# Gate and up products by Strassen's seven block products instead of eight

### What is the reference?

```python
def _gemma_mlp(x, gate_w, up_w, down_w):
    g = jnp.einsum('bsh,hi->bsi', x, gate_w)
    u = jnp.einsum('bsh,hi->bsi', x, up_w)
    return jnp.einsum('bsi,ih->bsh', jax.nn.gelu(g, approximate=True) * u, down_w)
...
x = x + _L0_cond_ref(...)    # base weight plus LoRA, mixed by cond
x = x + _L1_cond_ref(...)    # masked weights, mixed by cond
x = x + _L2_cond_ref(...)    # shared _gemma_mlp, and top 2 of 8 experts weighted
x = x + _L3_cond_ref(...)    # silu(x wu^T + bu) * (x wg^T + bg), times wd^T, plus bd
```

### Which lines change?

The gate and up weights of a unit, with the two halves of the features, are a 2x2 block matrix (A11, A12 for gate; A21, A22 for up). The tokens are another: features by chunks (B11, B21 for chunk 0; B12, B22 for chunk 1). The change computes the four result blocks by Strassen's method in Winograd's form. Seven block products replace eight, so a unit takes 7 x 3 = 21 matmuls for gate and up where it took 24, and the down product keeps its 12: 33 per unit for 36.

The sums of weight blocks S1 to S4 are made by GpSimd for two units at a time (128x256 each), and their high and low parts by ScalarE, GpSimd and VectorE. The sums of token blocks T1 to T4 are made once per batch and layer. Four products are chained in one PSUM bank (M1, M1+M6, +M7, +M4), and three states of this bank are copied to SBUF by ScalarE between the products (`snap`). VectorE adds the second bank (M2, then M5, then M5+M3) to these copies (`add_up`). The activation then reads SBUF, and chunk 0 takes its up value from the bank, chunk 1 from SBUF. Units alternate between two pairs of banks, and TensorE interleaves unit j with the rest of units j-1 and j-2. All loops are written out as straight code. The load of the second quarter of shared weights and some buffers of the setup are moved, since they share memory.

```diff
+W_A11, W_A12, W_A22, W_S1, W_S2, W_S3, W_S4 = range(7)
+X_B11, X_B21, X_B22, X_T1, X_T2, X_T3, X_T4 = range(7)
...
+        xs_hi = sb("xs_hi", [P, B, 7, MOVE], F32R)
+        xs_lo = sb("xs_lo", [P, B, 7, MOVE], F32R)
+        t_f = sb("t_f", [P, 4, MOVE])
...
+        work = sb("work", [P, 2, 3, MOVE])
...
+        s_f = sb("s_f", [P, 4, GW])
+        gu_hi = sb("gu_hi", [P, 2, 7, GW], F32R)
+        gu_lo = sb("gu_lo", [P, 2, 7, GW], F32R)
...
+        def acc(m, c):
+            return banks[2 * m + c]
+        def x_bank(j):
+            return banks[4 + 2 * (j % 2)]
+        def y_bank(j):
+            return banks[5 + 2 * (j % 2)]
...
+            def s_sums(n):
+                slot, c0 = raw_group(n)
+                a11, a12, a21, a22 = (raw_gu[:, slot, a, k, c0:c0 + GW] for a in range(2) for k in range(KD))
+                await_raw_gu(pool, n)
...
+                nc.gpsimd.tensor_tensor(s_f[:, 0, :], a21, a22, ALU.add).then_inc(s_sum, 1)
+                nc.gpsimd.tensor_tensor(s_f[:, 2, :], a11, a21, ALU.subtract).then_inc(s_sum, 1)
+                pool.wait_ge(s_sum, 4 * n + 1)
+                nc.gpsimd.tensor_tensor(s_f[:, 1, :], s_f[:, 0, :], a11, ALU.subtract).then_inc(s_sum, 1)
+                pool.wait_ge(s_sum, 4 * n + 3)
+                nc.gpsimd.tensor_tensor(s_f[:, 3, :], a12, s_f[:, 1, :], ALU.subtract).then_inc(s_sum, 1)
...
+                nc.gpsimd.tensor_tensor(t_f[:, i, :], in0, in1, ALU.subtract).then_inc(t_sum[i], 1)
...
+            for j in range(NU):
+                n = j // 2
+                if j % 2 == 0:
+                    if j + 2 < NU:
+                        s_sums(n + 1)
+                    if n:
+                        d_low(n)
+                elif j + 1 < NU:
+                    a_low(n + 1)
+                    s_low(n + 1)
...
+            def snap(j, i, made, count, home_free, freed, done):
+                act.wait_ge(made, count)
+                if freed >= 1:
+                    act.wait_ge(home_free, freed)
+                nc.scalar.activation(work[:, j % 2, i, :], x_bank(j)[:, :], ACT.Copy).then_inc(done, 1)
...
+            for j in range(NU + 1):
+                n = j // 2
+                if j < NU:
+                    snap(j, 0, m1_mm, j + 1, hlo_ok[0], j - 1, s1_ok)
...
+                    if j % 2 == 0 and j + 2 < NU:
+                        a_high(n + 1)
+                    if j != UNIT0[2]:
+                        gate(j, 0, c11_ok)
+                if j >= 1:
+                    h_high(j - 1, 0)
+                if j < NU:
+                    snap(j, 1, m6_mm, j + 1, hlo_ok[1], j - 1, u2_ok)
...
+                if j % 2 == 0:
+                    if j + 2 < NU:
+                        a22_high(n + 1)
+                    if 0 < j < NU:
+                        d_high(n)
+                elif j + 1 < NU:
+                    s_high(n + 1, 0)
+                if j >= 1:
+                    gate(j - 1, 1, c12_ok)
+                if j == UNIT0[2]:
+                    gate(j, 0, c11_ok)
+                if j % 2 and j + 1 < NU:
+                    s_high(n + 1, 1)
...
+                if j < NU:
+                    snap(j, 2, m7_mm, j + 1, h_ok[1], j - 1, u3_ok)
+                if j >= 1:
+                    h_high(j - 1, 1)
...
+            def product(j, bank, wi, xi, made, start, stop):
+                b = seg_of(j) % B
+                slot, u = (j // 2) % 2, j % 2
+                if first_unit(j) or j - 1 in UNIT0[:4]:
+                    pe.wait_ge(xs_hi_ok[xi], seg_of(j) + 1)
+                for i, (wt, y) in enumerate(((gu_hi, xs_hi), (gu_lo, xs_hi), (gu_hi, xs_lo))):
+                    if i == 2 and first_unit(j):
+                        pe.wait_ge(xs_lo_ok[xi], seg_of(j) + 1)
+                    mm = nc.tensor.matmul(bank[:, :], wt[:, slot, wi, u * P:(u + 1) * P], y[:, b, xi, :],
+                                          start=start and i == 0, stop=stop and i == 2, skip_group_check=True)
+                mm.then_inc(made, 1)
...
-            def gate_up(s, slot, b, c, weights_lo=None, tokens_lo=None):
-                for a, bank, free, made in ((0, act_ps, g_ok, act_mm), (1, lin_ps, h_ok, lin_mm)):
...
-                    n = 0
-                    for w, y in ((gu_hi, x_hi), (gu_lo, x_hi), (gu_hi, x_lo)):
...
-                        for k in range(KD):
-                            mm = nc.tensor.matmul(bank[:, :], w[:, slot, a * KD + k, :], y[:, k, tokens(b, c)],
-                                                  start=(n == 0), stop=(n == 3 * KD - 1))
-                            n += 1
-                    mm.then_inc(made, 1)
...
+            for j in range(NU + 1):
+                n = j // 2
+                if j < NU:
+                    if j >= 2:
+                        pe.wait_ge(h_ok[0], j - 1)
+                    else:
+                        pe.wait_ge(xt_lo, (CH + j + 1) * KD)
+                    if j % 2 == 0:
+                        pe.wait_ge(guhi_ok, 4 * n + 4)
+                        pe.wait_ge(gulo_ok, 3 * n + 3)
+                        pe.wait_ge(guls_ok, n + 1)
+                    product(j, x_bank(j), W_A11, X_B11, m1_mm, True, False)
+                    if j >= 2:
+                        pe.wait_ge(c12_ok, j - 1)
+                    product(j, y_bank(j), W_A12, X_B21, m2_mm, True, True)
+                if j < CH:
+                    x2(1, j)
+                if j >= 1:
+                    pe.wait_ge(u3_ok, j)
+                    product(j - 1, x_bank(j - 1), W_A22, X_T4, m4_mm, False, True)
+                if j < NU:
+                    pe.wait_ge(s1_ok, j + 1)
+                    product(j, x_bank(j), W_S2, X_T2, m6_mm, False, False)
+                if j >= 2:
+                    down(j - 2, 1)
...
+                if j >= 1:
+                    pe.wait_ge(c22_ok, j)
+                    product(j - 1, y_bank(j - 1), W_S4, X_B22, m3_mm, False, True)
+                    down(j - 1, 0)
...
+                if j < NU:
+                    pe.wait_ge(u2_ok, j + 1)
+                    product(j, x_bank(j), W_S3, X_T3, m7_mm, False, False)
+                    pe.wait_ge(c11_ok, j + 1)
...
+                    product(j, y_bank(j), W_S1, X_T1, m5_mm, True, False)
...
+            def add_up(j, i, snapped, made, done):
+                dve.wait_ge(snapped, j + 1)
+                dve.wait_ge(made, j + 1)
+                nc.vector.tensor_tensor(work[:, j % 2, i, :], y_bank(j)[:, :], work[:, j % 2, i, :], ALU.add
+                                        ).then_inc(done, 1)
+            def hidden(j, c):
+                s = seg_of(j)
+                b = s % B
+                dve.wait_ge(g_ok[c], j + 1)
+                if c == 0:
+                    dve.wait_ge(m4_mm, j + 1)
+                    lin = x_bank(j)[:, :]
+                else:
+                    dve.wait_ge(c22_ok, j + 1)
+                    lin = work[:, j % 2, 2, :]
...
+            for j in range(NU + 1):
+                n = j // 2
+                if j < NU:
+                    add_up(j, 0, s1_ok, m2_mm, c11_ok)
+                if j == 0:
+                    xt_low(1, 1)
+                if j >= 1:
+                    hidden(j - 1, 0)
+                if j >= 2 and j - 1 in UNIT0[1:4]:
+                    take(seg_of(j - 1) - 1, 0)
+                if j >= 1:
+                    h_low(j - 1, 0)
+                if j < CH:
+                    x2_out(1, j)
+                if j >= 1:
+                    add_up(j - 1, 1, u2_ok, m3_mm, c12_ok)
+                if j % 2 and j + 1 < NU:
+                    s_low(n + 1)
+                if j >= 1:
+                    hidden(j - 1, 1)
+                if j >= 2 and j - 1 in UNIT0[1:4]:
+                    take(seg_of(j - 1) - 1, 1)
+                if j < NU:
+                    add_up(j, 2, u3_ok, m5_mm, c22_ok)
+                if j >= 1:
+                    h_low(j - 1, 1)
```

More of the change, by code:

```diff
@@ L35, in cond_residual_stack, with seg_of, first_unit @@
     TC = MOVE // P
[L36 to L39, removed]
     PASSES = 3
+    QU = 4
+    QW = QU * P
+    GW = 2 * P
+    PASS_UNITS = moe_gate.shape[2] // P
     L3U = w_up.shape[1] // P
[L42 to L47, removed]
+    L2U = PASSES * PASS_UNITS
+    UNIT0 = [0, L2U, 2 * L2U, 2 * L2U + L3U, 2 * L2U + 2 * L3U]
+    NU = UNIT0[4]
+    SEGS = 4
+    L2Q = 2 * L2U // QU
+    L2G = 2 * L2Q
+    assert (KD, CH, B, L3U, PASS_UNITS, G * R, TC, TB) == (2, 2, 2, QU, 8, P, 4, 8)
+    def seg_of(j):
+        return sum(j >= u for u in UNIT0[1:])
+    def first_unit(j):
+        return j in UNIT0[:4]
     x_t = x.rearrange("b (t p) d -> p b t d", p=P)
@@ L131, in cond_residual_stack @@
         s_l1 = [sem(f"l1_in{n}") for n in range(G // 2)]
-        s_raw = [sem(f"raw_in{n}") for n in range(QPP)]
+        s_raw = [sem(f"raw_in{n}") for n in range(2)]
         s_l3 = [sem(f"l3_in{b}") for b in range(B)]
@@ L248, in _ @@
                 load_l3(b)
-            def freed(q):
```

(151 more changed lines are left out.)

785 lines of the change are left out of this document (415 added, 370 removed).

### What did one profiled run look like?

How to read it: one execution, slowest core, us unless ns; L and a number is a source line. 1 busy time by engine, 2 the same in 40 slices (tenths; PEclk the granted TensorE clock), 3 DMA queues, 4 the chain that set the end, 5 groups by cost and what they waited for, 6 DMA issues and landing times.

```text
span 513.0 us, 6645 instructions
## 1 busy us (share of the span) xinstructions
PE 500.7 (98%) x2286; PEld 415.2 (81%) x2286; DVE 205.1 (40%) x310; ACT 220.9 (43%) x405; POOL 132.6 (26%) x126
## 2 busy tenths in 40 slices
PE   5899999999999999999999999999999999999996
PEld 5788788888888888888888888888888888888884
DVE  2875543333333333335333343333333333444534
ACT  4444344444334434434644344434433443654432
POOL 0021132322222232222132352223222222262210
PEclk9999999999999999999999999999999999999999
DMA  6992040300403003030040030300300000000202
GB/s 172 348 304 60 1 123 0 123 0 0 123 1 119 3 0 123 0 103 21 0 123 1 1 122 0 123 1 0 123 0 0 0 1 0 1 1 0 83 0 82
DMA packets 28318, 29.29 MB, mean 57 GB/s; under 512 B 6672, under 2 KB 21648, under 8 KB 28304
## 3 DMA queue, kind: packets, MB, share of 16 engines
q1 hardware_dynamic: 28304, 29.12, 18.4%
HBM read 27.02 MB, written 2.10 MB: 57 GB/s over the span
## 4 chain that ended last, share of the span: by engine, by line
PE 94%; DVE 2%; DMA 1%; SPq 1%; issue 0%; ACT 0%; DVEq 0%
PE bank L630 59%; PE bank L641 19%; PE bank L645 10%; PE bank L573 2%; DMA l_nat<-in_L_cond_weight_dram 1%; PE bank L688 1%; PE bank L552 1%; DVE w_nat L740 1%; PE bank L702 1%; PE bank L544 1%; SPq L186 1%; PE bank L510 0%; PE bank L558 0%; DVE x_f L807 0%; DVE x_f L855 0%
## 5 line engine op out<-in xcount | busy, mean ns | idle before, releaser
L836 DVE SCALAR_TENSOR_TENSOR h_f<-g_f,w_pass,bank 128x512 f32<-128x512 f32 x96 | 71.8, 748 | 183.4 <-PE bank L630 183.2
L426 ACT ACTIVATE h_hi<-h_f 128x512 fp32r<-128x512 f32 x112 | 70.8, 632 | 171.2 <-DVE h_f L836 149.5
L630 PE MATMUL bank<-x_hi,gu_hi 128*128 128x512 f32 x448 | 138.9, 391 | 0.0
L630 PE MATMUL bank<-x_hi,gu_lo 128*128 128x512 f32 x448 | 138.1, 389 | 0.0
L630 PE MATMUL bank<-x_lo,gu_hi 128*128 128x512 f32 x448 | 138.0, 389 | 0.0
L844 DVE TENSOR_TENSOR h_lo<-h_f,h_hi 128x512 fp32r<-128x512 f32 x112 | 79.5, 710 | 77.7 <-ACT h_hi L426 77.7
L292 POOL TENSOR_TENSOR gu_lo<-raw_gu,gu_hi 128x512 fp32r<-128x512 f32 x48 | 61.9, 1290 | 181.0 <-ACT gu_hi L383 181.0
L630 PEld LDWEIGHTS bank<-x_lo,gu_hi 128*128 128x128 f32 x448 | 84.1, 188 | 17.6
L630 PEld LDWEIGHTS bank<-x_hi,gu_lo 128*128 128x128 f32 x448 | 84.1, 188 | 17.6
L630 PEld LDWEIGHTS bank<-x_hi,gu_hi 128*128 128x128 f32 x448 | 83.3, 188 | 16.6
L422 ACT ACTIVATE g_f<-bank 128x512 f32<-128x512 f32 x96 | 57.3, 597 | 77.8 <-PE bank L630 77.8
(11 more groups left out here) (85 smaller groups left out, 206.9 us busy)
## 6 DMA issues: line engine op xcount, KB each, us to landing
raw_gu<-n_L_cond_skill_gate_dram SPq DMA_DIRECT2D x8, 512.0 KB, 4.1
raw_gu<-in_L_cond_skill_up_dram SPq DMA_DIRECT2D x8, 512.0 KB, 5.6
raw_dn<-n_L_cond_skill_down_dram SPq DMA_DIRECT2D x8, 512.0 KB, 6.3
l_nat<-in_L_cond_weight_dram SPq DMA_DIRECT2D x4, 512.0 KB, 6.4
x_nat<-in_x_dram SPq DMA_DIRECT2D x4, 512.0 KB, 9.6
raw_gu<-_L_cond_shared_gate_dram SPq DMA_DIRECT2D x4, 512.0 KB, 5.0
raw_gu<-in_L_cond_shared_up_dram SPq DMA_DIRECT2D x4, 512.0 KB, 5.8
raw_dn<-_L_cond_shared_down_dram SPq DMA_DIRECT2D x4, 512.0 KB, 6.9
```

Source lines behind the costliest of these rows:

```text
L426: nc.scalar.activation(h_hi[:, c, :], h_f[:, c, :], ACT.Copy).then_inc(hhi_ok, 1)
L630: mm = nc.tensor.matmul(bank[:, :], w[:, slot, a * KD + k, :], y[:, k, tokens(b, c)], start=(n == 0), stop=(n == 3 * KD - 1))
L836: nc.vector.scalar_tensor_tensor(out=h_f[:, c, :], in0=g_f[:, c, :], scalar=w, in1=lin_ps[:, :], op0=ALU.mult, op1=ALU.mult).then_inc(h_ok, 1)
```

### How long did it take before?

| What | Value |
|---|---|
| Time, median of 3 runs (lowest to highest) | 515.18 us (514.41 to 517.51) |
| Span of the profiled execution (its own run time is not listed apart) | 513.0 us |
| TensorE matmul, busy | 500.7 us, 98% |
| TensorE weight load, busy | 415.2 us, 81% |
| ScalarE, busy | 220.9 us, 43% |
| VectorE, busy | 205.1 us, 40% |
| GpSimd, busy | 132.6 us, 26% |
| Granted TensorE clock | 1.000, every slice |
| Chain that ended last, by engine | PE 94%, DVE 2%, DMA 1% |
| Busy tenths of TensorE in 40 slices | 5899999999999999999999999999999999999996 |

### Did it help?

New time over old: 1.018, so slower.

The changed kernel takes 524.61 us (median of 4 runs, 524.05 to 525.34) against 515.57 us before. The ratio is 1.018, with a 95% interval from 1.0158 to 1.0202: it is slower, where 483 us was forecast. The profiled execution took 524.05 us and spans 522.3 us.

What follows compares the result with a forecast made beforehand. TensorE was taken to bound the kernel, busy for all of 100 us in the steady stretch. From 515.2 us, 38.2 us of matmuls go and 6 us of waits at start and borders come: 483 us, range 475 to 498.

Steps and rivals of the forecast that it cites:

- 168 matmuls of 0.2275 us leave the path, 38.2 us: Gate and up products on TensorE: three matmuls of 36 go in each of 56 units, all on the path.
- the chain hides: Products chained in one PSUM bank: two other products, 1.4 us, should cover one copy of 0.63 us; less well at ends.
- each engine stays below 7.51 us for a unit: Elementwise work per unit: ScalarE about 5.9 us, VectorE 5.6, GpSimd up to 4.2, all below TensorE's 7.51 us.
- 75 to 80% forecast: Load of ScalarE and VectorE per unit, against the 7.51 us that TensorE would take.
- the token work at the start and at the borders only, 6 us in all: Waits for token sums and parts: 3 us at the first unit, another 3 us where a batch or layer begins.
- above all at unit 52: Batch or layer beginnings, chiefly unit 52, whose sums GpSimd makes within about two units: 3 us in all.
- The start was priced at 3 us: First unit: it waits for the token sums T1 to T4 and their parts, an estimated 3 us.
- The rival, a pace set by the handovers: Every unit: ScalarE-VectorE handovers don't fit the interleave, 8.7 us a unit, 29 us more, 544 us; slower had chance 0.05.

### Why was the prediction wrong?

The main cause of the measured outcome: the change keeps its 38 us of matmuls, but loses 47 us to stalls of TensorE, and the largest piece of these that the runs took apart comes from the token work on GpSimd (sums of token blocks and their low parts). It holds up VectorE, on which TensorE's chain of products hangs. GpSimd isn't itself what TensorE waits for: no wait of TensorE in the changed kernel ended with one of its operations. With GpSimd's token operations cut to 8 columns, and the wait for the weight parts moved to the products that read them, the kernel took 503.97 us, against 521.11 us with only the wait moved and 524.61 us as changed. That is 17.1 us for GpSimd's token work. Without it, and with the wait moved, the changed kernel is faster than the one before (ratio 0.978), though that part of the computation is then left out.

Point by point:

- The forecast that 168 matmuls of 0.2275 us leave the path, 38.2 us, was right as to the matmuls. Their pace inside a run of products is 0.2267 us before and after. The pairs of units show what was kept: 14.96 us is the floor, 15.3 us is what pairs without token work take, and 16.7 us what the pairs in the midst of the token work take. The kernel before took 16.32 us.
- The forecast that the chain hides is the step that failed: each engine stays below 7.51 us for a unit, and two products of TensorE, 1.4 us, cover one copy of 0.63 us. The averages were near enough: VectorE and ScalarE came to 68 to 74% of the steady stretches, for 75 to 80% forecast. But the 1.4 us were set against the length of the copy and not against what stands ahead of it in ScalarE's order, and the durations were taken from a kernel in which GpSimd was busy for 31% of the time, where it now is for 58 to 70%. VectorE's low part of the weight sums S3 and S4 takes 0.69 us alone and 1.62 us beside a token operation of GpSimd. As changed, TensorE stood idle for 1.16 us ahead of a pair of units for it. With this wait put later, the copy of the bank of M1, a unit's first product, started 2.5 us after M1's last matmul had started, and TensorE stood idle for 1.39 us. That most VectorE operations with two SBUF operands grew longer didn't matter by itself: the low part of h went from 0.71 to 0.88 us in the mean, and was still at 0.86 us in the kernel without token work, in which TensorE was busy for 89.4 of the 90 us from 60 us on, for 84.9 as changed. An average says nothing about one operation that is 0.9 us late in an order that TensorE waits for.
- The forecast priced the token work at the start and at the borders only, 6 us in all. It gave no time to the token operations for the second and third segment, which are spread over units 3 to 13 and 28 to 38, in the middle of the steady stretch. All token work after the first segment, with what it does to VectorE, measured 20.5 us (521.11 to 500.64 us), and some 12 us of that lies in these units.
- The last segment's token work was seen as a risk ("above all at unit 52") but priced within 3 us. Units 48 to 53 took 8.4 us less without token work. The trace has stalls of 1.6 and 3.1 us in units 50 and 51, both gone without it. At the second one, GpSimd and VectorE take turns: each of their operations lasts 1.7 us, and ScalarE stands idle for 4.7 us. This is the timeline of the changed kernel:

```profile
457.85 1.73 POOL L418 TENSOR_TENSOR xs_lo<-t_f,xs_hi 128x512 fp32r<-128x512 f32 x1
...
458.36 1.77 DVE L992 TENSOR_TENSOR xs_lo<-x_f,xs_hi 128x512 fp32r<-128x512 f32 x1
...
459.55 1.72 POOL L366 TENSOR_TENSOR gu_lo<-raw_gu,gu_hi 128x512 fp32r<-128x512 f32 x1
...
460.05 1.76 DVE L992 TENSOR_TENSOR xs_lo<-t_f,xs_hi 128x512 fp32r<-128x512 f32 x1
...
462.45 0.72 ACT L591 ACTIVATE work<-work,bu_col 128x512 f32<-128x512 f32 x1 [4.70 <-DVE work L1055]
```

- TensorE waited for all weight parts of a pair ahead of the pair's first product, though the last two are read 6.5 us later. The forecast didn't look at this. Moved, it gives 3.9 us by the ratios. It gives no more, because the late VectorE operation then holds the same product stream three products later, by way of ScalarE's order.
- The end wasn't priced at all. Its last down product stood behind output transposes and a take-over on VectorE. With the order turned the kernel took 518.6 us, 5.6 us less by the ratios. Part of this is the clock: as changed, TensorE stood idle for 3.96 us shortly before that product, and the granted clock was 0.50 (1.2 GHz) while it ran; in the other order it ran at the full one.
- The start was priced at 3 us. The first gate and up matmul starts at 39.0 us instead of 31.2 us. Of this, 4.7 us is work of the second batch that was moved ahead of it (its merged matrix and its transposes), which the kernel before does later and so isn't lost, and 3.6 us is a wait for VectorE to empty the banks of these transposes. From there to unit 2 the 66 matmuls take 19.25 us, 4.3 us over their pace; the granted clock is 0.70 in the first 5.5 us of this, after the wait. That makes about 7.5 us lost at the start. This is read from the traces; no run took it apart.
- With the three pieces taken out together (token work after the first segment, early wait, order of the end) the kernel takes 497.3 us, 14.3 us above the forecast, of which 3 us were for borders that cost nothing here. The start can account for some 4 us beyond its price, pairs of 15.1 us for 14.96 for as much, and a stall beside ScalarE's table load for 1.6 us. No run tested these, and the rest stays open.
- The rival, a pace set by the handovers, was named with 8.7 us for every unit and 544 us. What came is 8.36 us for each of 14 units in the midst of the token work, 7.8 us for eight more at its borders, and 7.67 us for the units between. So it came near for a quarter of the units, not all, and its reason, serial handovers, wants the slowed VectorE operation beside it.

### What carries over to other kernels?

Taking work from the engine that bounds a kernel pays only if the operations that it waits for keep their durations, so a price from the old profile has to be checked against the new load of GpSimd: find the VectorE operations with two SBUF operands that will run beside it, and on which of them the bounding engine waits. The others may grow longer at no cost, as the low part of h did here. In a chain where three engines hand over in program order within a few hundred nanoseconds, one late operation reached the bounding engine by both routes that were tried. Moving the wait mostly moved the stall (3.9 us gained), while taking away what made the operation late removed it (17.1 us). To see whether a product or a copy is covered, count what stands ahead of it in its engine's order too, not its own length alone. Work that is done "now and then", such as the operands of the next segment, is best counted unit by unit and not spread over the whole.

### What did the runs show of the hardware?

A VectorE operation that reads two operands from SBUF took 0.69 us alone and up to 1.79 us beside a GpSimd operation. Where it took 1.62 us beside a token sum that GpSimd had begun 0.21 us earlier, it ended 0.56 us after GpSimd's operation did, as if it had hardly begun before. The same kind of operation with one operand in PSUM never took more than 0.693 us in 168 executions. GpSimd loses as well: its low part of a 128x512 block of raw gate and up weights took between 1.279 and 1.297 us in the kernel before, and 1.742 us in the median of the changed kernel, where the same operation for S1 and S2 kept 1.294 us. The Trainium skill, "SBUF — State Buffer", section "SBUF: two separate sides", describes this as an exclusive lock on a port pair which a GpSimd operation that reads SBUF and a VectorE operation with two SBUF inputs take for a whole instruction, whichever starts first. The traces agree in kind, with 1.62 us for 0.69 us when GpSimd was first, and with 0.692 us when GpSimd's token operations were cut to 8 columns. In one point they differ from it: where the two engines took turns in the last timeline above, one operation of each came every 1.70 us, under the 1.98 us of 0.69 and 1.29 us in series, so the two weren't kept apart for all of their length.
